# One semaphore for each constant, GpSimd casts of the masks, and a first layer norm from moment instructions

## The edit

Every constant gets a semaphore of its own (the two-column tile `bo` shares that of the key weights). The queue issues `bo` third instead of seventh, and the masks after the query and value weights. GpSimd casts both masks to bf16 instead of ScalarE; the first scores still wait for the causal mask, while the window mask is waited for only ahead of the layers. TensorE waits for the identity alone before it turns the tiles, and for the three projection weights and `bo` before it projects; it waits for the output weights where they are used.

The first layer norm was a chain on VectorE: sum, mean, centred copy, squares, sum, variance, an integer seed and three Newton steps, and one multiply over all four tiles. It becomes four `bn_stats` and four `bn_aggr` (one pair for each tile), a seed exp(-0.5 ln(var + eps)) from ScalarE, one Newton step on VectorE, and four two-operand scalings, after each of which the tile may be turned.

```diff
+        stats = sb("stats", [128, TT, 6])
+        moments = sb("moments", [128, TT, 2])
+        lnorm = sb("lnorm", [128, 3, TT])
+        eps = sb("eps", [128, 1])
...
-        const_in, x_loaded, table_loaded = sem("const_in"), sem("x_loaded"), sem("table_loaded")
+        x_loaded, table_loaded, ident_in = sem("x_loaded"), sem("table_loaded"), sem("ident_in")
+        wk1_in_sem, wq1_in_sem, wv1_in_sem, wo1_in_sem, mask_in_sem = (sem(name) for name in "wk1_in wq1_in wv1_in wo1_in mask_in".split())
...
-        NCONST = 16 * 7
...
-            for dst, src in ((ident[:, :], ident_in), (wk1, wk1_in), (wq1, wq1_in), (maskf, mask_in), (wv1, wv1_in),
-                             (wo1, wo1_in), (bo[:, :], bo_in)):
-                sp.dma_start(dst, src).then_inc(const_in, 16)
+            for dst, src, landed in ((ident[:, :], ident_dram, ident_in), (wk1, wk1_in, wk1_in_sem), (bo[:, :], bo_in, wk1_in_sem),
+                                     (wq1, wq1_in, wq1_in_sem), (wv1, wv1_in, wv1_in_sem), (maskf, mask_in, mask_in_sem),
+                                     (wo1, wo1_in, wo1_in_sem)):
+                sp.dma_start(dst, src).then_inc(landed, 16)
             load_projections(0)
             sp.dma_start(table[:, :, :, :], table_in).then_inc(table_loaded, 16)
...
         @block.gpsimd
         def _(pool):
 
+            nc.gpsimd.memset(eps[:, :], EPS).then_inc(zero_ready, 1)
             nc.gpsimd.memset(v1, 0.0).then_inc(f_v_zeroed, 1)
             nc.gpsimd.memset(most1, 0.0).then_inc(f_v_zeroed, 1)
             pool.wait_ge(f_v_zeroed, 1)
             nc.gpsimd.memset(v1.rearrange("p k (h c) -> p k h c", c=32)[:, :, :, CH], 1.0).then_inc(f_v_zeroed, 1)
             for a, value in ((mean_w[:, :], 1.0 / D), (half_neg[:, :], -0.5), (lift[:, :], 0.5 * LOG_LIFT * math.log(2.0)), (kT[:, 0, :, 0:W], 0.0)):
                 nc.gpsimd.memset(a, value).then_inc(zero_ready, 1)
-            pool.wait_ge(const_in, NCONST)
-            pool.wait_ge(zero_ready, 1)
+            pool.wait_ge(ident_in, 16)
+            pool.wait_ge(zero_ready, 2)
             nc.gpsimd.tensor_tensor(center_w[:, :], ident[:, :], mean_w[:, :], ALU.subtract).then_inc(zero_ready, 1)
+
+            pool.wait_ge(mask_in_sem, 16)
+            nc.gpsimd.tensor_copy(causal[:, :, :, :].rearrange("p a b c -> p (a b c)"), maskf[:, MASKS:MASKS + 1024]).then_inc(f_causal_ready, 1)
+            nc.gpsimd.tensor_copy(mask[:, :], maskf[:, 0:MASKS]).then_inc(const_ready, 1)
 
...
             tables(EXP_LN)
-            act.wait_ge(const_in, NCONST)
+            act.wait_ge(ident_in, 16)
             nc.scalar.copy(ident_b[:, :], ident[:, :]).then_inc(const_ready, 1)
-            nc.scalar.copy(mask[:, :], maskf[:, 0:192]).then_inc(const_ready, 1)
-            nc.scalar.copy(causal[:, :, :, :].rearrange("p a b c -> p (a b c)"), maskf[:, 192:1216]).then_inc(f_causal_ready, 1)
+
+            act.wait_ge(zero_ready, 1)
+            act.wait_ge(f_stats, 2 * TT)
+            nc.scalar.activation(lnorm[:, 0, :], moments[:, :, 1], ACT.Ln, bias=eps[:, 0:1]).then_inc(f_seeded, 1)
+            act.wait_ge(f_seeded, 1)
+            nc.scalar.activation(lnorm[:, 1, :], lnorm[:, 0, :], ACT.Exp, scale=-0.5).then_inc(f_seeded, 1)
 
             act.wait_ge(f_x_turned, 1)
             nc.scalar.copy(x1[:, :], pj[:, 0, :]).then_inc(f_x_ready, 1)
...
                 act.wait_ge(f_projected, 2 * j + 1)
                 nc.scalar.activation(k1[:, j, :], PROJ[j][0], ACT.Identity, bias=bo[:, 1:2]).then_inc(f_k_ready, 1)
 
+            act.wait_ge(wk1_in_sem, 32)
             keys_out(0)
...
         @block.vector
         def _(dve):
-            def rsqrt(link, y, m, tmp):
-
-                link(nc.vector.tensor_scalar(tmp.bitcast(i32), m.bitcast(i32), 1, None, ALU.logical_shift_right))
-                link(nc.vector.tensor_scalar(y.bitcast(i32), tmp.bitcast(i32), -1.0, MAGIC, ALU.mult, ALU.add))
-                for _ in range(NEWTON):
-                    link(nc.vector.scalar_tensor_tensor(out=tmp, in0=y, scalar=-0.5, in1=y, op0=ALU.mult, op1=ALU.mult))
-                    link(nc.vector.tensor_tensor(tmp, tmp, m, ALU.mult))
-                    link(nc.vector.scalar_tensor_tensor(out=y, in0=tmp, scalar=1.5, in1=y, op0=ALU.add, op1=ALU.mult))
-
-            def chain(counter, start):
-
-                steps = [start]
-
-                def link(ins):
-                    ins.then_inc(counter, 1)
-                    steps[0] += 1
-                    dve.wait_ge(counter, steps[0])
-                return link
-
             for a in (x, xa):
                 nc.vector.memset(a[64:128, 0:1], 0.0).then_inc(edge_ready, 1)
 
 
             dve.wait_ge(x_loaded, 16)
-            link = chain(f_ln_step, 0)
-            wide = lambda a: a.unsqueeze(2).broadcast_to([128, TT, D])
-            link(nc.vector.reduce_sum(st[:, 0, :], xtok[:, :, :], AX.X))
-            link(nc.vector.tensor_scalar(st[:, 1, :], st[:, 0, :], 1.0 / D, None, ALU.mult))
-            link(nc.vector.tensor_tensor(xtc, xtok[:, :, :], wide(st[:, 1, :]), ALU.subtract))
-            link(nc.vector.tensor_tensor(xtq, xtc, xtc, ALU.mult))
-            link(nc.vector.reduce_sum(st[:, 2, :], xtq, AX.X))
-            link(nc.vector.tensor_scalar(st[:, 3, :], st[:, 2, :], 1.0 / D, EPS, ALU.mult, ALU.add))
-            rsqrt(link, st[:, 4, :], st[:, 3, :], st[:, 5, :])
-            nc.vector.tensor_tensor(xtn, xtc, wide(st[:, 4, :]), ALU.mult).then_inc(f_normed, 1)
+            for t in range(TT):
+                nc.vector.bn_stats(stats[:, t, :], xtok[:, t, :]).then_inc(f_stats, 1)
+            for t in range(TT):
+                dve.wait_ge(f_stats, TT + t)
+                nc.vector.bn_aggr(moments[:, t, :], stats[:, t, :]).then_inc(f_stats, 1)
+
+            y, z = lnorm[:, 1, :], lnorm[:, 2, :]
+            dve.wait_ge(f_seeded, 2)
+            nc.vector.scalar_tensor_tensor(out=z, in0=y, scalar=-0.5, in1=y, op0=ALU.mult, op1=ALU.mult).then_inc(f_ln_step, 1)
+            dve.wait_ge(f_ln_step, 1)
+            nc.vector.scalar_tensor_tensor(out=z, in0=moments[:, :, 1], scalar=EPS, in1=z, op0=ALU.add, op1=ALU.mult).then_inc(f_ln_step, 1)
+            dve.wait_ge(f_ln_step, 2)
+            nc.vector.scalar_tensor_tensor(out=y, in0=z, scalar=1.5, in1=y, op0=ALU.add, op1=ALU.mult).then_inc(f_ln_step, 1)
+            dve.wait_ge(f_ln_step, 3)
+            for t in range(TT):
+                nc.vector.tensor_scalar(xtn[:, t, :], xtok[:, t, :], moments[:, t, 0:1], y[:, t:t + 1], ALU.subtract,
+                                        ALU.mult).then_inc(f_normed, 1)
 
             def queries_out(j):
                 dve.wait_ge(f_projected, 2 * j + 2)
...
         @block.tensor
         def _(pe):
             mm, tr = nc.tensor.matmul, nc.tensor.transpose
-            pe.wait_ge(const_in, NCONST)
-            pe.wait_ge(const_ready, 2)
-
-            pe.wait_ge(f_normed, 1)
+            pe.wait_ge(ident_in, 16)
             for t in range(TT):
+                pe.wait_ge(f_normed, t + 1)
                 done = tr(pj[:, 0, 128 * t:128 * t + 128], xtn[:, t, :], ident[:, :])
             done.then_inc(f_x_turned, 1)
             pe.wait_ge(f_x_ready, 1)
+            pe.wait_ge(wk1_in_sem, 32)
+            pe.wait_ge(wq1_in_sem, 16)
+            pe.wait_ge(wv1_in_sem, 16)
 
             def project(j):
...
                 first_pair(s)
                 second_pair(s)
 
+            pe.wait_ge(const_ready, 2)
             pe.wait_ge(zero_ready, NZERO)
             pe.wait_ge(edge_ready, 2)
...
                     turn_normed(3, 16)
                     pe.wait_ge(f_oF_ready, TT)
+                    pe.wait_ge(wo1_in_sem, 16)
                     mm(fb[:, 1, :], wo1, oF1[:, :], start=True, stop=True).then_inc(f_y_ready, 1)
```

More of the change, by code:

```diff
@@ L105 @@
 X_UNIT = 3
-NEWTON = 3
 RN_STEPS = 4
 LOG_LIFT = 16
-MAGIC = float(0x5f3759df)
 EXP_LN, GELU, SILU = "natural_log_exp_and_others", "gelu_and_others", "silu_and_others"
@@ L119, in past, with build @@
     return max(count, 0)
-def build(nc, x_in, table_in, ident_in, mask_in, wq1_in, wk1_in, wv1_in, wo1_in, bo_in, wattn_dram, wffn_dram, out):
-    fp32, bf16, i32 = mybir.dt.float32, mybir.dt.bfloat16, mybir.dt.int32
+def build(nc, x_in, table_in, ident_dram, mask_in, wq1_in, wk1_in, wv1_in, wo1_in, bo_in, wattn_dram, wffn_dram, out):
+    fp32, bf16 = mybir.dt.float32, mybir.dt.bfloat16
     ALU, ACT, AX = mybir.AluOpType, mybir.ActivationFunctionType, mybir.AxisListType
@@ L184, in build @@
         gate, hid = ffbuf[:, 0, :, :], ffbuf[:, 1, :, :]
-        st = sb("st", [128, 6, TT])
+        stats = sb("stats", [128, TT, 6])
+        moments = sb("moments", [128, TT, 2])
+        lnorm = sb("lnorm", [128, 3, TT])
+        eps = sb("eps", [128, 1])
         prod, res = rots[:, 0, 0:S], rots[:, 1, 0:S]
@@ L205, in build @@
         wv1, wo1, maskf = vflat[:, 1024:1152], wlast[:, 8 * S:8 * S + 128], vflat[:, 1280:2496]
```

(10 more changed lines are left out.)

## The program it belongs to

```python
def _layernorm(x, axis=-1, eps=1e-05):
    m = jnp.mean(x, axis=axis, keepdims=True)
    v = jnp.var(x, axis=axis, keepdims=True)
    return (x - m) / jnp.sqrt(v + eps)
...
    xn = _layernorm(x, axis=-1)
    s = _L0_attn_ref(xn, ...)        # 16 heads of 8, causal, 512 x 512 scores
    g = _silu(_L0_ffn_ref(xn, ...))  # 6 layers: windowed attention, then gelu feed-forward
    x = x + s * g
```

## Where the time went without the edit

| what | value |
|---|---|
| time before, median of 3 runs | 534.24 us (532.53 to 539.4) |
| profiled execution, slowest core (core 6) | 533.2 us |
| all cores in that execution | 521.6 to 533.2 us |
| TensorE busy in it | 491.7 us (92%) |
| VectorE, ScalarE, GpSimd busy | 395.5, 347.8, 321.1 us |
| granted TensorE clock of core 6, mean | 0.956 |

### Profiler output for the unedited kernel

One profiled execution on the slowest core, in us unless ns is written; L12 is line 12 of the kernel. 1 busy time (PEld: TensorE's weight loads), 2 busy tenths in 40 slices (PEclk: granted clock), 3 DMA queues, 4 the chain that ended last, 5 costly groups with the idle time before them and its releaser, 6 DMA issues.

```text
span 533.2 us, 22527 instructions; the slowest of 8 cores (521.6 to 533.2 us)
## 1 busy us (share of the span) xinstructions
PE 491.7 (92%) x9374; PEld 361.1 (68%) x9374; DVE 395.5 (74%) x715; ACT 347.8 (65%) x668; POOL 321.1 (60%) x357
## 2 busy tenths in 40 slices
PE   0989899987999999999999999998999999999874
PEld 0457666545677777777777777776677777777772
DVE  4334434656689888899888988888888998889433
ACT  1335433535478777787777877787678787777743
POOL 2001321864786687866878668786586867867310
PEclk9989977979899999999999999999999999999976
DMA  7600000105101411024210242102421021210100
GB/s 188 221 2 1 4 2 1 31 1 208 44 3 42 160 43 43 3 82 162 83 42 5 80 161 84 43 11 73 161 81 30 21 81 33 81 33 15 42 2 20
DMA packets 8467, 32.30 MB, mean 61 GB/s; under 512 B 1264, under 2 KB 2672, under 8 KB 7600
## 3 DMA queue, kind: packets, MB, share of 16 engines
q1 hardware_dynamic: 8368, 30.87, 18.1%
HBM read 18.80 MB, written 0.26 MB: 36 GB/s over the span
## 4 chain that ended last, share of the span: by engine, by line
PE 88%; ACT 3%; issue 3%; DVE 2%; DMA 2%; SPq 1%; POOL 0%; POOLq 0%; ACTq 0%; DVEq 0%
PE front L939 24%; PE so L1006 10%; PE tp L1015 8%; PE tq L951 8%; PE front L1038 6%; PE so L977 6%; PE so L845 4%; PE tp L988 4%; PE front L1046 3%; PE so L970 2%; PE front L1026 2%; PE front L800 2%; DMA bo<-in_bo 2%; PE tp L861 1%; PE front L816 1%
## 5 line engine op out<-in xcount | busy, mean ns | idle before, releaser
L939 PE MATMUL front<-wattn,x 128*128 128x512 f32 x288 | 148.2, 609 | 0.0
L383 POOL TENSOR_TENSOR rots<-rots,rn 128x512 f32<-128x512 f32 x96 | 100.0, 1042 | 42.3 <-DVE rn L690 42.3
L666 DVE TENSOR_TENSOR rots<-front,ltable 128x1024 f32<-128x1024 f32 x96 | 115.2, 1219 | 12.9 <-PE tq L951 5.9
L375 POOL TENSOR_TENSOR rots<-rots 128x512 f32<-128x512 f32 x96 | 121.5, 1273 | 0.0
L503 ACT ACTIVATE sq<-front 128x512 f32<-128x512 f32 x96 | 57.3, 597 | 21.1 <-PE front L939 21.0
L1006 PEld LDWEIGHTS so<-pT,vbuf 64*64 64x64 f32 x3072 | 50.9, 137 | 27.9 <-ACT pT L533 23.1
L395 POOL TENSOR_TENSOR p<-p,rinv 128x512 f32<-128x512 f32 x48 | 50.0, 1042 | 28.6 <-DVE rinv L716 28.6
L951 PEld LDWEIGHTS tq<-ident,rots 128*128 128x128 f32 x384 | 43.9, 141 | 29.9 <-issue 17.5
L1006 PE MATMUL so<-pT,vbuf 64*64 64x32 f32 x3072 | 56.5, 222 | 6.2 <-issue 4.0
L405 ACT ACT_TABLE_LOAD x47 | 60.3, 1283 | 1.6 <-PEq L1128 0.8
L951 PE MATMUL tq<-ident,rots 128*128 128x128 f32 x384 | 59.6, 278 | 1.1 <-ACT qT L522 1.0
(11 more groups left out here) (129 smaller groups left out, 794.3 us busy)
## 6 DMA issues: line engine op xcount, KB each, us to landing
wattn<-in_wattn SPq DMA_DIRECT2D x6, 1664.0 KB, 8.2
vbuf<-vbuf SPq DMA_DIRECT2D x24, 384.0 KB, 3.5
wffn<-in_wffn SPq DMA_DIRECT2D x6, 537.5 KB, 6.4
wattn<-in_wattn SPq DMA_DIRECT2D x6, 512.0 KB, 5.0
vbuf<-vbuf SPq DMA_DIRECT2D x18, 128.0 KB, 3.5
vbuf<-in_mask SPq DMA_DIRECT2D x1, 608.0 KB, 7.3
table<-in_table SPq DMA_DIRECT2D x1, 512.0 KB, 15.6
xtok<-in_x SPq DMA_DIRECT2D x1, 256.0 KB, 3.7
```

What stands on the lines that cost most here:

```text
L375: nc.gpsimd.tensor_tensor(own, own, other, ALU.add).then_inc(added, 1)
L383: nc.gpsimd.tensor_tensor(r3, r3, rn[:, n % 2, at:at + H // 2].unsqueeze(2).broadcast_to([128, H // 2, DH]), ALU.mult).then_inc(normed, 1)
L666: nc.vector.tensor_tensor(rots[:, qk::2, part].rearrange("p k (h d) -> p k h d", d=DH), src.unsqueeze(1).broadcast_to([128, 2, H // 2, DH] ...
L939: mm(pj[:, i % 2, :], x[:, 128 * t:128 * t + 128], wattn[:, l % 2, 512 * i:512 * i + 512], start=True, stop=True).then_inc(proj_ready, 1)
```

## On the chip

The kernel now needs 0.73% less time.

The changed kernel takes 529.5 us (median of 13 runs, 527.85 to 533.15), the kernel before 534.17 us (median of 13). The ratio is 0.9927, with a 95% interval of 0.9902 to 0.9953: faster by 0.7%, or 3.9 us (2.5 to 5.2), clear of the noise and inside the 2% band. The ratios in this document, unlike the medians, leave out executions in which the cores of one die were granted a lower clock and the time came out some per cent longer.

A forecast was written before the change was run, and what follows sets the result against it. The start was taken as bound by the last constant's landing, then the norm; projections at about 10.3 instead of 15.5 us give 534.2 - 5.2 = 529.0, with a little clock loss 529.3 us, range 526.3 to 533.0.

The forecast's parts named there:

- Its mechanism: First 16 us: constants and norm both precede the projections; shortening both takes 5.2 us off the path.
- the landing of the weights: Before the projections: wq and wv, 6.8 and 7.2 us from issue, land near 9.6 to 10.5 and bound the start.
- Carried to the end: After the projections: a TensorE and ScalarE chain starts only from them, so the 5.2 us gain reaches the end.
- 0.3 us back for the clock: Whole kernel: a little given back through the granted clock, from 529.0 to the predicted 529.3 us.
- The norm's own time: First norm on VectorE and ScalarE: x at 4.55 us, first tile scaled at about 7.8, last at 8.5.
- The start after: Projections in the changed kernel: start at about 10.3 us.
- the start before: Projections in the kernel before: start at 15.47 us, rounded to 15.5.
- GpSimd's cast: Mask cast of 1024 columns on GpSimd: an estimated 1.5 us, done before the first scores at about 15 us.
- the feared delay of the first scores: First scores: slow GpSimd cast holds them, with bo late and a lower clock, making 535.5 us; no separate chance given.

## Review

### Why the prediction was right

The prediction gave 529.3 us and the time is 529.5. Its mechanism holds: two paths led to the first turn of the tiles, the constants and the norm, both were shortened, and the shift reaches the end. One term, the landing of the weights, was mis-sized, and that the forecast is off by only 0.2 us is luck, as is shown below.

Executions and cores of one kernel differ by more than the effect, so two measures are used here. One is the start of the projections, the first matmuls on the normed x, as a mean of the eight profiled cores. The other is the span at equal clock: a straight line through the spans of all cores in the executions used for the ratio, against their mean granted clock (3.8 to 4.3 us for each 0.01), is read at 0.967.

**The cause, measured.** The gain is the earlier start of the projections, 4.9 us on the mean of the eight cores (14.47 to 9.58 us). It takes both parts. With the semaphores, the order and the casts changed and the old norm kept, the start came 2.2 us earlier (ratio 0.9978, interval 0.9951 to 1.0005). With the new norm alone it did not move (14.6 us; ratio 1.0036), since on the slowest core all tiles were normed by 9.2 us and waited until 13.4 for the last constant and the casts behind it. Together they give 4.9. The parts don't add: the start is the later of the two, and the norm had 3 us of slack only as long as the constants were late.

Semaphores, order and casts were not tried apart once the semaphores were split. Two rows of the kernel before give the share of the casts: after bo had landed at 13.04 us, they stood 0.6 us ahead of the first turn at 13.71 (start us, us, what).

```profile
13.06 0.30 ACT ident_b L410
13.36 0.26 ACT mask L411
```

For the order there is an estimate. In the old order bo landed at 12.0 us on the mean of the cores, and the projections wait for it together with the key weights; with the new norm they could not have started before 12.0, against 9.6 as measured.

| kernel | projections start, mean of 8 cores | against before | span at granted clock 0.967 | against before |
|---|---|---|---|---|
| before | 14.5 us | | 528.1 us | |
| changed | 9.6 | -4.9 | 522.9 | -5.2 |
| changed, old norm | 12.3 | -2.2 | 525.9 | -2.2 |
| before, new norm | 14.6 | +0.1 | 528.3 | +0.2 |
| changed, norm held back 11 us | 20.5 | +6.0 | 534.5 | +6.4 |
| before, bo issued third | 14.0 | -0.5 | 527.7 | -0.3 |

**Carried to the end.** The prediction passed the shift of the start on to the end whole. With the norm held back by 11.0 us of added work the projections started 10.9 us later than in the changed kernel, and the span at equal clock grew by 11.5; the ratio to the kernel before was 1.0137 (1.0101 to 1.0174) for a start 6.0 us later. The table says the same of every edit, within 0.6 us. On the profiled slowest core it looked otherwise, 6.4 us at the projections and 2.0 in the span (533.2 to 531.2). Of the missing 4.4, about 1.5 is its granted clock (0.956 before, 0.952 after, at 3.8 us for 0.01). The other 2.9 has no row behind it: single cores scatter about the lines by 2.0 us before and 1.6 after, and this core's span lies 0.8 us above the line before and 2.6 after. One place where the clock differs is this stretch of that core, before and then after (stretch and length in us; PE, PEld, DVE, ACT and POOL busy with counts; granted clock, DMA share, GB/s):

```profile
300.00:400.00 100.00, 97.52 (x2004) 73.78 (x2003) 86.64 (x161) 76.57 (x148) 74.02 (x77) 1.00 0.25 82
```

```profile
300.00:400.00 100.00, 96.38 (x1967) 72.18 (x1966) 84.15 (x153) 73.44 (x142) 72.50 (x75) 0.98 0.26 82
```

In 100 us of the layers, where the program is the same, the clock was granted at 1.00 in one execution and at 0.98 in the other. Why a core gets which clock stays open. The prediction gave 0.3 us back for the clock. The mean granted clock was 0.9678 in the kernel before and 0.9669 in the changed one, which at these slopes is about 0.35 us, but too small a difference to be told from none.

**The step that was mis-sized.** The prediction let the landing of the query and value weights (wq and wv) set the start of the projections, at 10.3 us. It took their time from issue to landing from the slowest core before, 6.8 and 7.2 us, where the mean of the cores is 6.2 and 6.7. In the changed kernel they took 5.6 and 5.3 on the slowest core, 5.7 and 5.6 on the mean, and were there at 8.4 and 8.6. For wv the 608 KB mask no longer stands ahead of it, which fits but was not tried alone. The norm, the turns and the copy bind instead, at 9.04 on the slowest core and 9.6 on the mean: on seven of the eight cores the projections start 5.3 us after VectorE begins on x, and only on one does wv come last, by about 0.2 us. The norm's own time was well sized: about 3.3 us from x to the first scaled tile, as measured (3.72 to 7.06).

The sum came near by luck, since two errors cancel. The start after was put 0.7 us too late (10.3 for 9.6), and the start before, taken from the slowest core, 1.0 us later than the mean (15.5 for 14.5): 5.2 forecast, 4.9 measured. GpSimd's cast was put at 1.5 us and took 1.04, with 2.5 us to spare ahead of its user on the slowest core, so the feared delay of the first scores did not come.

**The late constant.** bo stood last in the queue and was the name at the wait: issued at 4.75 us, landed at 13.04. Moving it alone to third place made it land at 7.3, but the output weights wo (64 KB), now last, landed at 12.2 and the ratio was 1.0013 (0.9981 to 1.0044). What held the start was the wait for all seven loads, whichever was last. The Trainium skill, page "DMA: Bandwidth & Descriptors", section "Queues, rings and completion order", says that each DMA engine takes the descriptors of a ring in order and that the semaphore's increment lands only after every earlier write of that engine. By that rule a load of 1 KB at the end of a queue is at least as late as what stands ahead of it; the trace agrees, with 8.3 us for bo as seventh and 5.0 to 5.1 as third. It doesn't account for all of it: in the kernel before bo landed 2.2 us after wo, the load ahead of it (10.8 and 13.04 us), and why stays open.

### What to carry to other kernels

When one semaphore covers several loads, the consumer waits for the last in the queue; give each load its own, put them in order of use, and don't expect much from moving the load that the profile names at the wait. Before shortening a chain, look at the second path into the same instruction: a shorter norm was worth nothing before the constants were freed and 2.7 us after. Where executions differ by more than the effect, compare the time of a milestone over all cores, and spans at equal granted clock, instead of one slowest core.

### What the runs showed of the hardware

- GpSimd cast 128x1024 from fp32 to bf16 in 1.04 us, the same as ScalarE before (1.04), and 128x192 in 0.35: 0.83 ns for each further column. The Trainium skill, "GPSIMD Engine Reference", section "Elementwise — side-by-side cycle accounting", gives about 1.8 cycles an element at 1.2 GHz as the best case of a tight loop, an estimate of 1.54 us for 1024 columns, and 1.03 cycles where the loop is bound by its read and write ports, an estimate of 0.88. The trace agrees with the second, though spans on GpSimd are rough in this profile.
- With the multiplies added ahead of the norm, VectorE (two fp32 inputs of 512 columns) worked beside the same casts. On core 1 they took 1.26 and 0.80 us instead of 1.04 and 0.35, and GpSimd's small subtraction 0.77 instead of 0.46. Over the eight cores the small cast took 0.80 to 0.81 us on every one, the large one 1.04 to 1.41. VectorE was slowed too: on every core one multiply of the fourteen, the one beside the casts, took 1.41 to 1.54 us instead of 0.69, and the second, beside the subtraction, 0.83; this is why the added work took 11.0 us. The first two lines are GpSimd's, the third sums up the multiplies (shortest, median and longest in ns), all of core 1.

```profile
11.53 1.26 POOL L334 CAST causal<-vbuf 128x1024 bf16<-128x1024 f32 x1 [6.71 <-DMA vbuf<-in_mask]
12.75 0.80 POOL L335 CAST mask<-vbuf 128x192 bf16<-128x192 f32 x1
...
L585 DVE TENSOR_TENSOR sq<-xtok x14: 691/692/1406, 3.8 to 14.1; 128x512 f32<-128x512 f32 x14
```

- Four moment instructions over 128 columns took 0.87 us and four aggregations of six values 0.83: at this size the aggregation costs as much as the pass over the data.
